# Second quantile: seven of eight candidates per step, overlapped checks, early Gelu, first tile in halves

### What does this kernel compute?

```python
def _quant_act_int8(x):
    amax = jnp.maximum(jnp.quantile(jnp.abs(x), 1.0 - 0.005), EPS)
    s = QMAX / amax
    q = jnp.clip(jnp.round(x * s), QMIN, QMAX) / s
    return x + jax.lax.stop_gradient(q - x)

h = _layernorm(x, ln_g, ln_b)
h = _qlinear(h, w1)                       # quantile 1, ternary weights, 512 -> 2048
h = jax.nn.gelu(h, approximate=False)
out = _qlinear(h, w2)                     # quantile 2 over all of gelu(h), 2048 -> 512
```

### Which lines change?

The steps of the search look at the first seven of every segment's eight candidates (1792 instead of 2048 elements an engine); the eighth ones are counted once, at the end, one half on each engine. ScalarE loads Gelu's table before the search, and after each step's count applies Gelu to a 512-wide piece of the first two kept tiles; two more pieces follow the last check. The checks' small operations stand in another order, and the output scales are computed between the flag and the read of it. Integers, transposes, copy and product of the first tile go in two halves, and TensorE takes the first tile's product before the second tile's transposes.

```diff
+Z_TOP7 = CAND2 // 2 * 7 // 8
+        z_top7 = [at.rearrange("p (s e) -> p s e", e=8)[:, :, 0:7] for at in cand2]
+        z_eighth = [at.rearrange("p (s e) -> p s e", e=8)[:, :, 7] for at in cand2]
...
@@ ScalarE
+            def gelu_piece(n):
+                gelu(xs_t[:, GW * n:GW * (n + 1)], signal=n % (HID // GW) == HID // GW - 1)
+            nc.scalar.preload_act_table_set("gelu_and_others")
             for i in range(Z_STEPS):
                 act.wait_ge(S["sel2_thr"], i + 1)
-                nc.scalar.activation(junk2[:, CAND2 // 2:CAND2], cand2[1], ACT.Sign, scale=-1.0,
+                nc.scalar.activation(junk2[:, CAND2 // 2:CAND2 // 2 + Z_TOP7], z_top7[1], ACT.Sign, scale=-1.0,
                                      bias=c_cand, accum_out=cnt_a).then_inc(S["sel2_acnt"], 1)
+                gelu_piece(i)
             act.wait_ge(S["sel2_thr"], Z_STEPS + 1)
+            nc.scalar.activation(junk2[:, CAND2 // 2:CAND2 // 2 + CAND2 // 16], z_eighth[1], ACT.Sign, scale=-1.0,
+                                 bias=c_zt, accum_out=cnt_a).then_inc(S["sel2_acnt"], 1)
             nc.scalar.activation(c_t, c_zt, ACT.Gelu, scale=c_gelu).then_inc(S["sel2_acnt"], 1)
+            for n in range(Z_STEPS, 2 * HID // GW):
+                gelu_piece(n)
...
-            gelu_kept(0)
-            gelu_kept(1)
-            for k in range(OCT):
+            for half in range(2):
+                evacuate_q2T_half(half)
+            gelu_kept(2)
+            for k in range(1, OCT):
@@ VectorE
-                ts(junk2[:, 0:CAND2 // 2], cand2[0], c_cand, None, ALU.is_ge, ALU.add,
+                ts(junk2[:, 0:Z_TOP7].rearrange("p (s e) -> p s e", e=7), z_top7[0], c_cand, None, ALU.is_ge, ALU.add,
                    accum_out=cnt_d).then_inc(S["sel2_cnt"], 1)
...
             dve.sem_inc(S["sel2_thr"], 1)
+            ts(junk2[:, 0:CAND2 // 16], z_eighth[0], c_zt, None, ALU.is_ge, ALU.add, accum_out=cnt_d)\
+                .then_inc(S["sel2_cnt"], 1)
             ch.link(tt(c_f, c_zt, c_lo, ALU.subtract))
             ch.link(ts(c_cond, c_f, 1.0, None, ALU.is_lt))
+            dve.wait_ge(S["sel2_acnt"], Z_STEPS + 2)
             ch.link(ts(c_f, c_f, 2.0 * Z_HALF - 1, c_cond, ALU.is_gt, ALU.max))
-            for half in range(2):
-                eighth = cand2[half].rearrange("p (s e) -> p s e", e=8)[:, :, 7]
-                last = ts(junk2[:, half * CAND2 // 16:(half + 1) * CAND2 // 16], eighth, c_zt, None, ALU.is_ge,
-                          ALU.add, accum_out=cnt16[:, half:half + 1])
-            last.then_inc(S["sel2_cnt"], 1)
+            ch.link(ts(c_b, c_t, GELU_DIP, c_f, ALU.is_le, ALU.max))
+            def output_scales(ch):
+                ch.link(ts(c_a, c_t, QUANT_EPS, None, ALU.max))
+                ch.link(nc.vector.reciprocal(c_rec, c_a))
+                ch.mark(ts(c_s2, c_rec, QMAX, None, ALU.mult))
+                ch.link(stt(c_outs, c_a, 1.0 / QMAX, c_gam2, ALU.mult, ALU.mult))
             dve.wait_ge(S["sel2_tot"], Z_STEPS + 1)
-            ch.link(ts(c_a, bank[7][:, 0:1], 0.5, None, ALU.is_gt))
-            dve.wait_ge(S["sel2_acnt"], Z_STEPS + 1)
-            ch.link(ts(c_b, c_t, GELU_DIP, None, ALU.is_le))
-            ch.link(tt(c_a, c_a, c_f, ALU.max))
-            ch.link(tt(flag_i[:, 1:2], c_a, c_b, ALU.max))
+            ch.link(ts(flag_i[:, 1:2], bank[7][:, 0:1], 0.5 - P * CAND2 // 32, c_b, ALU.is_gt, ALU.max))
             dve.sem_inc(S["dve_flag2"], 1)
+            output_scales(ch)
             full = dve.value_load(flag_i[0:1, 1:2], min_val=0, max_val=1)
...
+            def integers_half(half):
+                dve.wait_ge(S["act_g2"], 1)
+                v, q = [at[:, half * HID // 2:(half + 1) * HID // 2] for at in (xs_t, q2[:, 0, :])]
+                fs = Chain(dve, S["q1_step"], GROUPS + 1 + 2 * half)
+                fs.link(ts(v, v, c_s2, ROUND, ALU.mult, ALU.add))
+                fs.link(ts(q, v, ROUND + QMAX, ROUND, ALU.min, ALU.subtract))
+                ts(q, q, QMIN, None, ALU.max).then_inc(S["dve_q2"], 1)
@@ TensorE
+            def transpose_q2_half(half):
+                pe.wait_ge(S["dve_q2"], half + 1)
+                for j in range(half * JT // 2, (half + 1) * JT // 2):
+                    last = tr(q2T_bank(0)[:, j, :], q2[:, 0, j * P:(j + 1) * P], ident_b)
+                last.then_inc(S["pe_q2"], 1)
...
                 for j in range(JT):
+                    if halves and j == JT // 2:
+                        pe.wait_ge(S["act_q2"], 2)
                     last = mm(bank[4 + k % 4], q2T[:, k % 2, j, :], w2T[:, j, :],
                               start=j == 0, stop=j == JT - 1)
...
             pe.wait_ge(S["ld_w2"], 16 * JT)
-            transpose_q2(0, 0)
+            for half in range(2):
+                transpose_q2_half(half)
+            output(0, 0, halves=True)
+            transpose_q2(0, 1)
             octet(0)
```

More of the change, by code:

```diff
@@ L507, in _ @@
                 if OCT <= u < TILES - 4:
-                    sp.wait_ge(S["dve_q2"], u + 1)
+                    sp.wait_ge(S["dve_q2"], u + 2)
                     load_z(u + 4)
@@ L933, in _, with gelu @@
                 act.wait_ge(st_z[j], 16 * KEPT0)
+            def gelu(v, signal=True):
+                ins = nc.scalar.activation(v, v, ACT.Gelu, scale=c_gelu)
+                if signal:
+                    ins.then_inc(S["act_g2"], 1)
+            def gelu_piece(n):
+                gelu(xs_t[:, GW * n:GW * (n + 1)], signal=n % (HID // GW) == HID // GW - 1)
+            nc.scalar.preload_act_table_set("gelu_and_others")
             for i in range(Z_STEPS):
                 act.wait_ge(S["sel2_thr"], i + 1)
-                nc.scalar.activation(junk2[:, CAND2 // 2:CAND2], cand2[1], ACT.Sign, scale=-1.0,
+                nc.scalar.activation(junk2[:, CAND2 // 2:CAND2 // 2 + Z_TOP7], z_top7[1], ACT.Sign, scale=-1.0,
                                      bias=c_cand, accum_out=cnt_a).then_inc(S["sel2_acnt"], 1)
+                gelu_piece(i)
             act.wait_ge(S["sel2_thr"], Z_STEPS + 1)
+            nc.scalar.activation(junk2[:, CAND2 // 2:CAND2 // 2 + CAND2 // 16], z_eighth[1], ACT.Sign, scale=-1.0,
+                                 bias=c_zt, accum_out=cnt_a).then_inc(S["sel2_acnt"], 1)
             nc.scalar.activation(c_t, c_zt, ACT.Gelu, scale=c_gelu).then_inc(S["sel2_acnt"], 1)
+            for n in range(Z_STEPS, 2 * HID // GW):
+                gelu_piece(n)
             act.wait_ge(S["dve_flag2"], 1)
@@ L954, in _ @@
             nc.end_all_ifs()
-            def gelu(v):
-                nc.scalar.activation(v, v, ACT.Gelu, scale=c_gelu).then_inc(S["act_g2"], 1)
             def gelu_kept(u):
@@ L967, in evacuate_q2T @@
             def evacuate_q2T(o, k):
-                act.wait_ge(S["pe_q2"], OCT * o + k + 1)
+                act.wait_ge(S["pe_q2"], OCT * o + k + 2)
                 if k >= 2 or not is_first(o):
@@ L972, in evacuate_q2T, with evacuate_q2T_half @@
                 nc.scalar.copy(q2T[:, k % 2, :, :], q2T_bank(k % 2)).then_inc(S["act_q2"], 1)
-            gelu_kept(0)
-            gelu_kept(1)
-            for k in range(OCT):
+            def evacuate_q2T_half(half):
+                js = slice(half * JT // 2, (half + 1) * JT // 2)
+                act.wait_ge(S["pe_q2"], half + 1)
+                nc.scalar.copy(q2T[:, 0, js, :], q2T_bank(0)[:, js, :]).then_inc(S["act_q2"], 1)
+            for half in range(2):
+                evacuate_q2T_half(half)
+            gelu_kept(2)
+            for k in range(1, OCT):
                 if k + 2 < OCT:
@@ L1448, in _ @@
                 dve.wait_ge(S["sel2_tot"], i + 1)
-                ch.link(ts(c_a, bank[7][:, 0:1], float(RANK2 - P * CAND2 // 4), step, ALU.is_ge, ALU.mult))
+                ch.link(ts(c_a, bank[7][:, 0:1], float(RANK2 - P * Z_TOP7 // 2), step, ALU.is_ge, ALU.mult))
                 if i + 1 < Z_STEPS:
@@ L1492, in _ @@
                     fs.link(tt(c_t, c_t, c_km, ALU.max))
+                output_scales(Chain(dve, S["full2_step"], 3 * BITS + 1))
             nc.end_all_ifs()
[L1494 to L1497, removed]
             dve.sem_inc(S["dve_s2"], 1)
@@ L1505, in integers @@
                 dve.wait_ge(S["act_g2"], u + 1)
-                fs = Chain(dve, S["q1_step"], GROUPS + 1 + 2 * u)
+                fs = Chain(dve, S["q1_step"], GROUPS + 3 + 2 * u)
                 fs.link(ts(v, v, c_s2, ROUND, ALU.mult, ALU.add))
@@ L1509, in integers @@
                 if k >= 2 or not is_first(o):
-                    dve.wait_ge(S["pe_q2"], u - 1)
+                    dve.wait_ge(S["pe_q2"], u)
+                fs.link(ts(q, v, ROUND + QMAX, ROUND, ALU.min, ALU.subtract))
[5 more added lines that the diff above has]
+                fs.link(ts(v, v, c_s2, ROUND, ALU.mult, ALU.add))
                 fs.link(ts(q, v, ROUND + QMAX, ROUND, ALU.min, ALU.subtract))
@@ L1519, in tile_out @@
                 stt(x1g[:, k, :], bank[4 + k % 4], c_outs, x1g[:, k, :], ALU.mult, ALU.add).then_inc(S["dve_out"], 1)
```

(19 more changed lines are left out.)

### What does the profiler show before the change?

How to read it: one execution, slowest core, us unless ns; L and a number is a source line. 1 busy time by engine, 2 the same in 40 slices (tenths; PEclk the granted TensorE clock), 3 DMA queues, 4 the chain that set the end, 5 groups by cost and what they waited for, 6 DMA issues and landing times.

```text
span 896.6 us, 14180 instructions
## 1 busy us (share of the span) xinstructions
PE 770.3 (86%) x4539; PEld 368.0 (41%) x4582; DVE 726.1 (81%) x1746; ACT 538.6 (60%) x737; POOL 272.3 (30%) x222
## 2 busy tenths in 40 slices
PE   5689989989999999899899985059999905999998
PEld 4353353353453443533534422024444403555554
DVE  7668868779789788787797769859999986888885
ACT  3876437527635553465274265147889766888883
POOL 0223257175274464571752527000011100000000
PEclk9899999999999999999999998559999955999999
DMA  9996203213231231032132302727676006389992
GB/s 278 340 366 184 47 19 128 60 45 98 53 109 31 50 126 41 24 126 59 42 101 53 112 8 74 151 72 289 262 302 265 16 1 236 117 306 360 364 362 86
DMA packets 89642, 129.19 MB, mean 144 GB/s; under 512 B 41933, under 2 KB 61261, under 8 KB 84481
## 3 DMA queue, kind: packets, MB, share of 16 engines
q1 hardware_dynamic: 84896, 113.61, 38.6%
q10 hardware_dynamic: 4705, 15.07, 4.7%
HBM read 65.39 MB, written 47.45 MB: 126 GB/s over the span
## 4 chain that ended last, share of the span: by engine, by line
PE 55%; DVE 25%; issue 7%; ACT 6%; SPq 3%; DMA 2%; DVEq 0%; POOL 0%; ACTq 0%; POOLq 0%
PE quad L1909 12%; DVE mid L1413 10%; DVE m_max L1117 6%; PE quad L1683 6%; PE quad L1577 5%; PE quad L1652 3%; PE quad L1899 3%; ACT qst L735 3%; PE quad L1657 3%; PE quad L1649 3%; PE quad L1637 3%; PE quad L1661 3%; SPq L393 3%; PE quad L1628 3%; PE quad L1586 2%
## 5 line engine op out<-in xcount | busy, mean ns | idle before, releaser
L711 ACT ACTIVATE wmix<-quad 128x512 f32<-128x512 f32 x160 | 82.5, 632 | 137.7 <-PE quad L1637 137.2
L1909 PE MATMUL quad<-wmix,piece 128*128 128x512 bf16 x496 | 113.9, 383 | 1.0 <-issue 0.2
L1830 PE MATMUL quad<-wmix,stage 128*128 128x512 bf16 x501 | 112.9, 383 | 2.2 <-issue 1.5
L1117 DVE TENSOR_REDUCE m_max<-quad 128x8 f32<-128x1240 f32 x64 | 89.7, 1447 | 16.9 <-PE quad L1612 16.7
L562 POOL TENSOR_TENSOR stage<-late,stage 128x512 f16<-128x512 f32 x32 | 45.8, 1432 | 154.1 <-DVE stage L1140 154.1
L1577 PE MATMUL quad<-wmix,stage 128*128 128x512 f16 x384 | 88.4, 385 | 3.8 <-POOL stage L562 2.5
L1683 PE MATMUL quad<-stage,wmix 128*128 128x512 f16 x336 | 74.9, 379 | 0.0
L1830 PEld LDWEIGHTS quad<-wmix,stage 128*128 128x128 bf16 (+1 forms) x512 | 49.4, 99 | 60.1 <-issue 4.1
L1909 PEld LDWEIGHTS quad<-wmix,piece 128*128 128x128 bf16 x512 | 49.4, 99 | 54.5 <-issue 2.6
L1607 PE MATMUL quad<-mask_b,mats 128*128 128x310 bf16 x256 | 47.0, 307 | 28.7 <-DVE m_max L1117 10.1
L972 ACT COPY piece<-quad 128x2048 bf16<-128x2048 bf16 x32 | 59.7, 1864 | 17.9 <-PE quad L1899 17.9
(11 more groups left out here) (278 smaller groups left out, 1540.2 us busy)
## 6 DMA issues: line engine op xcount, KB each, us to landing
stage<-z_spill SPq DMA_DIRECT2D x24, 1024.0 KB, 7.7
z_spill<-qst SPq DMA_DIRECT2D x24, 512.0 KB, 2.9
z_spill<-piece SPq DMA_DIRECT2D x18, 512.0 KB, 2.6
xs<-in_w ACTq DMA_DIRECT2D x8, 1024.0 KB, 10.1
piece<-in_w SPq DMA_DIRECT2D x16, 512.0 KB, 5.4
x_spill<-xs SPq DMA_DIRECT2D x8, 1024.0 KB, 3.9
qst<-x_spill SPq DMA_DIRECT2D x32, 256.0 KB, 7.8
out<-qst SPq DMA_DIRECT2D x32, 256.0 KB, 7.4
```

The costliest lines, as they stand in the source:

```text
L711: nc.scalar.activation(PT[:, c % 2, i, :], bank[i], ACT.Exp, scale=SCALE)\
L1117: nc.vector.tensor_reduce(m_maxv[:, t, :, 2 * cp:2 * cp + 2], src.rearrange("p i (c m) -> p i c m", c=2), AX, ALU.max)\
L1830: last = mm(dst[:, n * GW:(n + 1) * GW], hqT[:, k, bass.ds(P * t, P)], w1T[:, k, j * P:(j + per_bank) * P], start=k == 0, stop=k == CC - 1)
L1909: last = mm(bank[4 + k % 4], q2T[:, k % 2, j, :], w2T[:, j, :], start=j == 0, stop=j == JT - 1)
```

### How long did it take before?

| what | value |
|---|---|
| time, median of 3 (range) | 897.8 us (896.42 to 897.82) |
| profiled execution: its time, its span | 898.47 us, 896.6 us |
| TensorE busy | 770.3 us (86%) |
| VectorE busy | 726.1 us (81%) |
| ScalarE busy | 538.6 us (60%) |
| mean granted TensorE clock | 0.947 of full speed |
| 720 to 740 us: TensorE, VectorE, ScalarE busy; clock | 1.25, 17.20, 14.16 of 20 us; 0.51 |
| ScalarE idle before the first and the third step's Sign | 3.08 and 1.11 us |
| TensorE's first transposes (after 7.29 us idle) | at 749.07 us |
| transposes ahead of the second, third and fourth product | at 759.46, 763.81 and 768.16 us |
| granted clock, 749 to 758 us; 758 to 762 us | 0.51; 1.00 |
| one Gelu of 128x2048; one copy of a transposed tile | 2.00 us; 1.86 us |
| 762 to 880 us: TensorE, VectorE, ScalarE busy; clock | 117.26, 104.97, 103.28 of 118 us; 1.00 |

### Faster or slower?

The kernel now needs 0.55% less time.

The changed kernel takes 892.72 us (median of 4 runs, 890.8 to 893.27) against 897.46 us (median of 4, 896.42 to 897.82). The ratio is 0.9945, with a 95% interval of 0.9925 to 0.9965: a small gain, but clear of the noise. The profiled execution took 893.27 us, its span is 891.4 us (898.47 and 896.6 before).

A forecast was written before the change was run, and what follows sets the result against it. The serial passage up to the second tile's product, after which TensorE runs without a gap, was taken as the bound. Of 7.9 us won, some 4.6 arrive (second product near 755.8 instead of 760.36): 893.2 us, range 891.2 to 895.6.

The forecast's parts named there:

- The steps: Six search steps before the flag: 1792 elements for 2048 at 0.94 ns each, 0.24 us a step, 1.4 us in all.
- The checks: From the last step's update to the flag's end, 3.3 us: about 1.6 us less.
- Scales and Gelu: Between flag and first integers: 0.7 us of scales hide behind the flag's read; integers, 1.3 us late, no longer follow Gelu.
- ScalarE's idle time in the steps: In each search step: 1.1 us idle on ScalarE holds a 512-wide Gelu of about 0.6 us.
- The rival of two table loads a step: In the search steps: Sign and Gelu need different tables, two 1.28 us loads a step, about 906 us; slower 0.04.
- The halves: First tile's output: 1.7 us of integers instead of 3.3; first product starts near 746.4 instead of 754.27.
- the clock rise 8.9 us after TensorE's restart: First product: clock rises near 752.5, so its 16 matmuls run nearly all at the low clock, 6.8 us, not 5.2.
- The total: Whole kernel: 893.2 us, range 891.2 to 895.6; chance of faster 0.91.

### Why was the prediction right, and where a step of it missed?

**The main cause** of the 4.7 us (897.46 to 892.72 us) is the shorter serial passage ahead of the output stage: counted from the start of the second quantile's search, the first tile's integers begin at 22.08 us instead of 26.14. Of these 4.06 us, 1.60 are the six steps, 1.16 the checks, and 1.30 lie between the flag and the integers. (The flag is the checks' result, which each engine reads to learn whether the exact search must run.) With only that kept and the first tile whole again, the kernel took 892.05 us against 896.56, a ratio of 0.9948 where the full change has 0.9945. With only the halves and the new order on the kernel before it took 895.63 us against 896.49, a ratio of 0.9988. The steady output stage is unchanged: TensorE and VectorE are busy for 117.26 and 104.95 us of the stretch from 762 to 880 us (117.26 and 104.97 before), and from the second product to the last addition it is 133.2 us in every trace, so the passage's gain arrives. With the first tile whole the last addition comes 5.02 us earlier than before the change, 173.88 to 168.86 us after the search's start: 4.06 us are the passage, the other 1.0 is the clock, which rose 2.2 us into the first product instead of 4.1 (2 us less at half rate). The halves and a still earlier rise bring the other 1.25 us of the changed kernel's 6.27. These sizes are each from one trace; that the passage is most of the gain is what the two ratios show.

**The steps: right, a little small.** Forecast 0.24 us a step and 1.4 us in all; measured 0.27 (2.35 to 2.08 us) and 1.60. The slope had been drawn through a count of 256 elements that are eight apart. Between 1792 and 2048 elements it is 1.05 ns an element instead of the 0.94 taken; drawn on down to 256 by that (an estimate), the count would take 0.46 us, and it took 0.67. ScalarE has the like: 256 elements eight apart took 0.75 us there, 1792 in runs of seven 1.79 us. The Trainium skill, "ScalarE: Activation LUTs", section "What ACT_TABLE_LOAD costs", gives 280 ns and 0.833 ns an element for such an ACTIVATE. By estimate from these figures that is 1.77 us for 1792, which this trace bears out, and 0.49 us for 256, which it doesn't: the measurement decides. The Trainium skill, "SBUF — State Buffer", section "Door 1: The DMA port swizzle", says that reads which cross to a new 16-byte line each time pay a penalty; elements eight apart do that here, and both engines' rows agree with it, though no run varied the stride.

**The checks: too large by a half microsecond.** Forecast about 1.6 us less between the last update and the flag, measured 1.16 (3.26 to 2.10). ScalarE's share of the eighths took the 0.75 us, and the Gelu of the check had to wait for it.

**Scales and Gelu: the sum right, two reasons wrong.** The prediction had the first integers 3.85 us earlier, measured 4.06 from the search's start. But the four savings it named, 1.4 us of steps, 1.6 of checks, 0.7 of scales hidden behind VectorE's read of the flag and 1.3 of a late Gelu, add up to 5.0. The scales were not hidden. Before the change they stood behind the 1.03 us read, now they stand ahead of it: 0.16 us to the first of them, 0.61 us for the four and then the same 1.03 us of read make the 1.80 us from the flag to the first integers. Of the 3.10 us of before only the 1.33 us of waiting for Gelu went. So a saving that never came and checks priced 0.4 us too high were made up for in the forecast by a sum lower than its terms: the nearness of 3.85 to 4.06 is partly luck. The prediction also gave weight to ScalarE's idle time in the steps. With all eight pieces moved out of the steps, ahead of the flag's read, the first integers came at 22.07 us, the same. With them behind the flag's read they came at 23.38. What pays is that Gelu doesn't wait for the flag, 1.30 us at the first integers; where in the time before it stands is free. In the times of these kernels the 1.30 us are within the noise (892.24 us against 896.56 with the pieces ahead of the read, 892.74 against 896.49 with them behind it).

**The rival of two table loads a step** did not come: Gelu's table is loaded once ahead of the search, at 718.22 us for 1.28 us, and the Signs that follow run with it.

**The halves: the first product right, the clock wrong.** Forecast for the first product was 746.4 us with the search's start of before, thus 26.9 us after it; measured 26.65 by the weight load, 27.18 by the first recorded matmul. Then the prediction let the clock rise 8.9 us after TensorE's restart, as in the trace of before, and priced the first product at 6.8 us. In the profiled run of the changed kernel the clock rose about 5 us after the restart, tile 1's transposes began 4.7 us after the first product's start, and the second product started 34.4 us after the search's start where 36.3 had been forecast. That step failed: a rise seen once was carried over as a fixed delay. With the same code in that stretch and the Gelus merely moved, the rise came 2.9 us later and the last addition 1.4 us later; the second product then started 35.8 us after the search's start, near the 36.3 forecast, so the forecast's chain was sound for a rise near the one it assumed. What sets the rise stays open. "TensorE: Matmul & The Clock Gate", section "What's actually happening", in the Trainium skill says that the low clock is the default and activity releases it, and the traces agree: each rise came during the first product, after transposes, never in the idle time ahead of them.

**What the halves are worth** hangs on that rise. From the search's start to the last addition, the kernel with the first tile whole took 168.86 us (clock's rise 32.4 us after the search's start). With halves and the new order it was 167.61 us in the changed kernel and 167.57 with extra matmuls ahead of the transposes (rise at 29.1 and 29.0), but 169.03 us with the Gelus moved out of the steps (rise at 32.0). So with the rise at 32 us the halves and the new order show no gain. In the times (a ratio of 0.9945 to the kernel before with halves, 0.9948 without) they can't be told from nothing either. On the kernel before, halves and order alone gave a ratio of 0.9988 (0.9977 to 0.9999) and a last addition 1.6 us earlier, with the rise at 34.3 us instead of 38.4; how much of that is the clock isn't known.

**The total** came out 0.5 us from the forecast partly by an offset. The stretch that the change touches shrank by 6.27 us in the two traces, not by 4.6, but the search began 1.07 us later in the second trace, by nothing the change touches, and a clock that rises as late as in the variant with the Gelus moved would take 1.4 us of it; how often it does so in the changed kernel itself one trace can't say.

Left open: what an earlier rise would bring. The attempt to provoke one with 3.75 us of extra matmuls left the rise at 29.0 us. By the chain of waits it would bring little, as tile 2's Gelu, integers and transposes end with tile 1's copy (753.86 and 1.07 us; 753.03 and 1.87 us), but that wasn't tried.

### What carries over to other kernels?

Ahead of a stage that one engine fills without a gap, count the serial chain only, up to the first piece of work from which that engine never waits again; here that was the second tile's product. An operation moved to the other side of a wait on the same engine, as the scales here, saves nothing if it still stands on the path. Work moved out of a wait pays only by the wait it leaves: moved ahead of the flag's read the Gelus brought the first integers 1.3 us forward, moved further into idle time nothing more. Time won where TensorE works at the low clock counts about half as long as the rise stays in place (0.74 of 1.30 us in one pair of traces), so give such a term a range instead of the delay of one trace, and compare stages from their own start when what lies before them shifts by more than the effect.

### What did the runs show of the hardware?

- The granted clock rose from 0.50 to 1.00 between about 5 and 8.8 us after TensorE's first transposes in the eight traces (4.9 in the profiled run after, 8.8 before, 7.8 with the Gelus out of the steps). Counted from the search's start the rises lay between 29.0 and 38.4 us. Each fell within the first product; 3.75 us of matmuls ahead of the transposes, followed by pauses of 0.45 and 0.82 us, did not bring it forward.
- A strided read of 256 elements, eight apart, took 0.75 us on ScalarE and 0.67 us on VectorE, where the per-element cost between 1792 and 2048 elements, 0.27 us for 256 on VectorE, leads one to expect less (0.46 us on VectorE, an estimate).
- Reading the flag costs VectorE 1.03 us from its last scale operation to the first integers, in the changed kernel as in the variants with the Gelus ahead of that read, and as much from the flag to the first scale operation in the kernel before; with the Gelus behind it ScalarE sets the start, 1.30 us later.
